# Scoring two attention heads at once in the two 64-row halves of the array, with shared two-bank units

**Trace summary.** The page is one execution under the profiler, slowest core; times in us unless marked ns, Lnnn a source line. Parts: engine busy times, 40 slices in busy tenths (PEclk is TensorE's granted clock), DMA queues, the critical chain, the costliest instruction groups (busy, mean ns, idle before and its releaser), DMA issues.

```text
span 552.8 us, 9510 instructions
## 1 busy us (share of the span) xinstructions
PE 462.6 (84%) x3141; PEld 207.2 (37%) x3141; DVE 374.0 (68%) x818; ACT 300.7 (54%) x602; POOL 132.7 (24%) x150
## 2 busy tenths in 40 slices
PE   4358499978898999899778999899868999998762
PEld 2134255554332344544322344444332323332231
DVE  5056366764698776747968876739977788855335
ACT  2104356535556778565356777556436677667420
POOL 2760220215003303302304304104222200103205
PEclk9998799979999999999989999999989999999977
DMA  1680041004110601300022403200100600000000
GB/s 46 89 136 7 11 78 29 2 4 79 40 39 4 104 15 31 70 20 2 4 61 40 78 2 52 63 6 2 40 5 22 94 1 2 1 2 2 20 0 20
DMA packets 23480, 18.25 MB, mean 33 GB/s; under 512 B 4040, under 2 KB 23192, under 8 KB 23432
## 3 DMA queue, kind: packets, MB, share of 16 engines
q1 hardware_dynamic: 22728, 16.64, 16.0%
q0 software_dynamic: 704, 0.99, 1.3%
HBM read 3.40 MB, written 1.05 MB: 8 GB/s over the span
## 4 chain that ended last, share of the span: by engine, by line
PE 57%; DVE 18%; issue 13%; ACT 5%; POOL 3%; DMA 2%; SPq 2%; POOLq 0%; DVEq 0%; ACTq 0%
PE heads_bank L772 13%; PE score_bank L755 11%; PE max_bank L717 10%; DVE row_max L883 10%; PE misc L662 3%; PE misc L621 3%; PE misc L615 2%; PE misc L671 2%; PE misc L738 2%; PE misc L632 2%; SPq L423 2%; PE max_bank L720 1%; ACT probs L1082 1%; DMA k_stack<-parts_k 1%; PE score_bank L758 1%
## 5 line engine op out<-in xcount | busy, mean ns | idle before, releaser
L883 DVE TENSOR_REDUCE row_max<-max_bank 128x1 f32<-128x512 f32 (+3 forms) x432 | 267.1, 665 | 126.7 <-PE max_bank L720 85.8
L1082 ACT ACTIVATE probs<-score_bank 128x512 f32<-128x512 f32 (+1 forms) x432 | 226.6, 588 | 120.0 <-PE score_bank L758 65.5
L717 PE MATMUL max_bank<-k_stack,q_stack 100*128 100x512 bf16 (+3 forms) x512 | 167.9, 351 | 22.7 <-DMA k_stack<-parts_k 13.5
L755 PE MATMUL score_bank<-q_stack,k_stack 100*128 100x512 bf16 (+3 forms) x512 | 164.0, 348 | 8.2 <-ACT probs L1082 3.9
L772 PE MATMUL heads_bank<-probs,v_ones 128*9 128x512 f32 (+3 forms) x1024 | 115.6, 521 | 0.4
L755 PEld LDWEIGHTS score_bank<-q_stack,k_stack 100*128 100x128 bf16 x512 | 49.9, 99 | 115.4 <-ACT probs L1082 58.1
L717 PEld LDWEIGHTS max_bank<-k_stack,q_stack 100*128 100x128 bf16 x512 | 50.6, 100 | 86.6 <-DVE row_max L883 46.4
L720 PE MATMUL max_bank<-mask_qk,ident_bf 128*128 128x128 bf16 x256 | 51.8, 227 | 0.0
L758 PE MATMUL score_bank<-mask_kq,ident_bf 128*128 128x128 bf16 x256 | 50.2, 223 | 0.0
L558 POOL TENSOR_SCALAR spikes<-membrane 128x512 bf16<-128x512 f32 x15 | 26.5, 1773 | 32.6 <-DVE membrane L990 32.6
L1086 ACT COPY heads_t<-heads_bank 128x512 f32<-128x512 f32 x32 | 18.8, 587 | 18.4 <-PE heads_bank L772 17.8
(11 more groups left out here) (178 smaller groups left out, 437.2 us busy)
## 6 DMA issues: line engine op xcount, KB each, us to landing
q_stack<-parts_q SPq DMA_DIRECT2D x48, 128.0 KB
k_stack<-parts_k SPq DMA_DIRECT2D x96, 64.0 KB
x_normed<-in_L_attn_x_dram SPq DMA_DIRECT2D x4, 256.0 KB, 3.7
x_added<-in_L_attn_x_dram SPq DMA_DIRECT2D x4, 256.0 KB, 3.4
out_dram<-result SPq DMA_DIRECT2D x4, 256.0 KB, 2.4
q_stack<-max_rows SPq DMA_DIRECT2D x32, 8.0 KB
q_stack<-zero_rows SPq DMA_DIRECT2D x8, 32.0 KB
raw_fc<-in_L_ffn_W_fc_dram POOLq DMA_DIRECT2D x1, 256.0 KB, 6.6
```

Of the source, the lines that this page charges most:

```text
L717: last = pe.matmul(bank[:, k * width:(k + 1) * width], q_stack[n][0:ROWS, pair, qb * P:(qb + 1) * P], k_stack[n][0:ROWS, pair, half, 0:wid ...
L755: last = pe.matmul(at, k_stack[n][0:ROWS, pair, half, kb * P:(kb + 1) * P], q_stack[n][0:ROWS, pair, first:TOKENS], start=True, stop=(l == 1))
L883: dve.tensor_reduce(to, scores, AX_X, ALU.max).then_inc(unit_read, 1)
L1082: act.activation(to, src, ACT.Exp).then_inc(tile_read, 1)
```

**Starting point.**

| | before |
|---|---|
| median of 3 executions | 552.34 us (551.94 to 555.1) |
| span of the profiled execution | 552.8 us, 9510 instructions |
| TensorE busy | 462.6 us (84%) |
| VectorE busy | 374.0 us (68%) |
| ScalarE busy | 300.7 us (54%) |
| GpSimd busy | 132.7 us (24%) |
| mean granted TensorE clock | 0.963 of full speed |
| chain that ended last | PE 57%, DVE 18%, issue 13%, ACT 5% |
| ScalarE exponentials (L1082) | 432 instructions, 226.6 us busy |
| key-side mask matmuls (L758) | 256 instructions, 50.2 us busy |

**Reference program.**

```python
x = x + L0_attn(layernorm(x))   # latent projections folded into q, k, v weights; causal, 16 heads of 8
x = x + L0_ffn(layernorm(x))    # one 128x128 weight rounded to 4 bits, a bias, a rank-16 addition
x = x + L1_attn(layernorm(x))   # q, k, v and output by circulant 128x128 weights; 16 heads of 8, no mask
x = x + L1_ffn(layernorm(x))    # square(relu(x W_fc)) W_proj, then 5 spiking steps, counted

# the core of each attention
attn = einsum('bqhd,bkhd->bhqk', q, k) / sqrt(8)
attn = softmax(where(causal, attn, -inf))          # no mask in layer 1
y = einsum('bhqk,bkhd->bqhd', attn, v)
```

**Patch.**

- A stack now holds the six products of one head in 48 rows of one half of the partitions (0 to 63) and those of a second head in the other half; the tile's maximum takes two rows more. One score of 100 rows becomes one of 48 or 50 rows, and the two heads of a pair stand in different halves of the array and write to different banks.
- The six separate banks become three pairs of two, shared by units and tiles in one order of fills (`fills_of`); a fill waits until the fill three before it has been read. VectorE's maximum and ScalarE's exponential read two banks with one instruction.
- The causal mask is added by four matmuls of 64 rows for each pair of heads and each side, instead of two of 128 rows.
- Two groups of heads accumulate in the bank of the products with v: each head has 18 columns of weights instead of 9, of which those of the other group are zero. The copy, the transpose and the reciprocal behind them are made once for two groups.
- The stacks are filled by 24 transfers instead of 19, and the loop of two turns is written out.

The core of the diff:

```diff
-TERM_ROWS = 2 * HEAD_DIM
-MAX_ROW = len(Q_PARTS) * TERM_ROWS
-ROWS = MAX_ROW + 4
...
+HALF = P // 2
+MAX_ROW = len(Q_PARTS) * HEAD_DIM
+ROWS = MAX_ROW + 2
...
+V_COLS = 2 * (HEAD_DIM + 1)
+COUPLES = GROUPS // 2
...
-    0: (((0, (0, 2, 1, 3)), (1, (0, 1)), (1, (2, 3))), ((2, (0,)), (2, (1,)), (2, (2,))),
-        ((2, (3,)), (3, (0,)), (3, (1,))), ((3, (2,)), (3, (3,)))),
-    1: tuple(tuple((qb, (j,)) for j in range(GROUP)) for qb in range(BLOCKS)),
+    0: (((0, (0, 1)), (1, (0, 1))), ((2, (0,)), (2, (1,))), ((3, (0,)),), ((3, (1,)),)),
+    1: tuple(((qb, (0,)), (qb, (1,))) for qb in range(BLOCKS)),
...
 TILES = {
-    0: (ONE_EACH, ONE_EACH, ((0, 1), (2, 3)), ((0, 1, 2, 3),)),
-    1: (ONE_EACH,) * BLOCKS,
+    0: (((0,), (1,)), ((0,), (1,)), ((0, 1),), ((0, 1),)),
+    1: (((0,), (1,)),) * BLOCKS,
 }
-SCORE_BANKS, MAX_BANKS = 3, 3
+SCORE_PAIRS = 3
...
+def fills_of(slot):
+    tiles = [("E", slot, t) for t in range(len(tiles_of(slot)))]
+    ahead = slot + LEAD
+    units = [("M", ahead, u) for u in range(len(units_of(ahead)))] if ahead < SLOTS else []
+    if len(tiles) >= len(units):
+        first, second = tiles, units
+    else:
+        first, second = units, tiles
+    out = []
+    while first or second:
+        if first:
+            out.append(first.pop(0))
+        if second:
+            out.append(second.pop(0))
+    return out
+FILLS = [("M", s, u) for s in range(LEAD) for u in range(len(units_of(s)))]
+for _s in range(SLOTS):
+    FILLS += fills_of(_s)
+FILL_AT = {f: k for k, f in enumerate(FILLS)}
...
-    if at == 1 and group > 0:
-        return [("heads", group - 1)]
+    if at == 1 and group > 0 and group % 2 == 0:
+        return [("heads", group // 2 - 1)]
...
-STACK_DMAS = len(Q_PARTS) + 2 * len(K_PARTS) + 1
+STACK_DMAS = 2 * len(Q_PARTS) + 2 * len(K_PARTS)
...
-    return [(chain, batch, "zero", 0, 0, 0)] + [
-        (chain, batch, t, part, term, half)
-        for t, of in (("q", Q_PARTS), ("k", K_PARTS)) for part in range(3)
-        for term in range(len(of)) if of[term] == part for half in range(1 if t == "q" else 2)]
+    return [(chain, batch, t, part, term, half)
+            for t, of in (("q", Q_PARTS), ("k", K_PARTS)) for part in range(3)
+            for term in range(len(of)) if of[term] == part for half in range(2)]
...
-        def prob_view(k, l, kb, j):
+        def prob_at(l, kb, jp, a):
             width = q_blocks(l, kb)[1]
-            return probs[k][:, j * width:(j + 1) * width]
...
-            def score_unit(slot, u, turn):
-                l, n = layer_of(slot), stack_of(slot)
-                g = slot // BLOCKS % GROUPS
-                qb, js = units_of(slot)[u]
-                count = turn * T_UNITS + UNITS_BEFORE[slot] + u
-                bank = max_banks[(UNITS_BEFORE[slot] + u) % MAX_BANKS]
+            def await_pair(at):
+                if at < SCORE_PAIRS:
+                    return
+                kind, slot, k = FILLS[at - SCORE_PAIRS]
+                if kind == "E":
+                    pe.wait_ge(tile_read, TILES_BEFORE[slot] + k + 1)
+                else:
+                    pe.wait_ge(unit_read, UNITS_BEFORE[slot] + k + 1)
+            def score_unit(slot, u):
+                l, n, group = layer_of(slot), stack_of(slot), slot // BLOCKS
+                qb, jps = units_of(slot)[u]
+                at = FILL_AT[("M", slot, u)]
+                banks = score_pairs[at % SCORE_PAIRS]
                 if slot % PHASE_SLOTS == 0 and u == 0:
-                    if slot == PHASE_SLOTS:
-                        pe.wait_ge(minus_loaded[1], 16 * 2)
-                    pe.wait_ge(stack_loaded[n], turn * STACK_DONE + (slot // (2 * PHASE_SLOTS) + 1) * STACK_DONE)
-                wait(pe, unit_read, count - MAX_BANKS + 1)
+                    pe.wait_ge(stack_loaded[n], (slot // (2 * PHASE_SLOTS) + 1) * STACK_DONE)
+                await_pair(at)
                 width = (qb + 1) * P if l == 0 else TOKENS
-                for k, j in enumerate(js):
-                    pair, half = 2 * g + j // 2, j % 2
-                    last = pe.matmul(bank[:, k * width:(k + 1) * width], q_stack[n][0:ROWS, pair, qb * P:(qb + 1) * P],
-                                     k_stack[n][0:ROWS, pair, half, 0:width], start=True, stop=(l == 1))
+                for k, jp in enumerate(jps):
+                    pair = pair_of(group, jp)
+                    for a in range(2):
+                        lo = HALF * a
+                        last = pe.matmul(banks[:, a, k * width:(k + 1) * width],
+                                         q_stack[n][lo:lo + MAX_ROW, pair, qb * P:(qb + 1) * P],
+                                         k_stack[n][lo:lo + MAX_ROW, pair, 0:width], start=True, stop=(l == 1))
                     if l == 0:
-                        last = pe.matmul(bank[:, (k + 1) * width - P:(k + 1) * width], ident_bf[:], mask_qk[:],
-                                         start=False, stop=True)
+                        end = (k + 1) * width
+                        for a in range(2):
+                            rows = slice(HALF * a, HALF * a + HALF)
+                            pe.matmul(banks[:, a, end - P:end], pick[rows, HALF:3 * HALF], mask_qk[rows, :],
+                                      start=False, stop=False)
+                        for a in range(2):
+                            rows = slice(HALF * a, HALF * a + HALF)
+                            last = pe.matmul(banks[:, a, end - HALF:end], pick[rows, 0:P], mask_qk[rows, 0:HALF],
+                                             start=False, stop=True)
                 last.then_inc(unit_full, 1)
...
-            def score_tile(slot, t, turn):
+            def score_tile(slot, t):
                 l, n = layer_of(slot), stack_of(slot)
                 group, kb = divmod(slot, BLOCKS)
-                g = group % GROUPS
-                index = TILES_BEFORE[slot] + t
-                bank = score_banks[index % SCORE_BANKS]
+                at = FILL_AT[("E", slot, t)]
+                banks = score_pairs[at % SCORE_PAIRS]
                 if kb == 0 and t == 0:
-                    pe.wait_ge(max_loaded[group % 2], turn * (16 * T_GROUPS // 2) + 16 * (group // 2 + 1))
-                pe.wait_ge(tile_read, turn * T_TILES + index + 1)
+                    if slot % PHASE_SLOTS == 0 and slot < 2 * PHASE_SLOTS:
+                        pe.wait_ge(minus_loaded[n], 16 * 2)
+                    pe.wait_ge(max_loaded[group % 2], 32 * (group // 2 + 1))
+                await_pair(at)
                 first, width = q_blocks(l, kb)
-                for k, j in enumerate(tiles_of(slot)[t]):
-                    pair, half = 2 * g + j // 2, j % 2
-                    at = bank[:, k * width:(k + 1) * width]
-                    last = pe.matmul(at, k_stack[n][0:ROWS, pair, half, kb * P:(kb + 1) * P],
-                                     q_stack[n][0:ROWS, pair, first:TOKENS], start=True, stop=(l == 1))
+                for k, jp in enumerate(tiles_of(slot)[t]):
+                    pair = pair_of(group, jp)
+                    for a in range(2):
+                        lo = HALF * a
+                        last = pe.matmul(banks[:, a, k * width:(k + 1) * width],
+                                         k_stack[n][lo:lo + ROWS, pair, kb * P:(kb + 1) * P],
+                                         q_stack[n][lo:lo + ROWS, pair, first:TOKENS], start=True, stop=(l == 1))
                     if l == 0:
-                        last = pe.matmul(at[:, 0:P], ident_bf[:], mask_kq[:], start=False, stop=True)
+                        begin = k * width
+                        for a in range(2):
+                            rows = slice(HALF * a, HALF * a + HALF)
+                            pe.matmul(banks[:, a, begin:begin + P], pick[rows, 0:P], mask_kq[rows, :],
+                                      start=False, stop=False)
+                        for a in range(2):
+                            rows = slice(HALF * a, HALF * a + HALF)
+                            last = pe.matmul(banks[:, a, begin:begin + HALF], pick[rows, HALF:3 * HALF],
+                                             mask_kq[rows, HALF:P], start=False, stop=True)
                 last.then_inc(tile_full, 1)
...
-            def times_v(slot, js, turn):
+            def times_v(slot):
                 l, n = layer_of(slot), stack_of(slot)
                 group, kb = divmod(slot, BLOCKS)
-                first, width = q_blocks(l, kb)
-                if js[0] == 0:
-                    pe.wait_ge(tile_read, turn * T_TILES + TILES_BEFORE[slot + 1] + SCORE_BANKS)
-                    if kb == 0:
-                        pe.wait_ge(heads_free, turn * T_GROUPS + group + 1)
-                for j in js:
-                    h = GROUP * (group % GROUPS) + j
-                    last = pe.matmul(heads_bank[32 * j:32 * j + HEAD_DIM + 1, first:TOKENS], v_ones[n][:, kb, h, :],
```

(182 more changed lines are left out.)

453 lines of the change are left out of this document (218 added, 235 removed).

**Outcome.** The edit cost 6.1% of the run time.

The changed kernel takes 586.46 us (585.89 to 587.22), against 552.14 us for the kernel before in the same runs: a ratio of 1.0613, with a 95% interval from 1.0566 to 1.0661. It is slower by 34.3 us.

The account below looks back on a forecast made before the run. TensorE, busy for 84% of the span, was taken to bound the kernel before; after, VectorE at about 335 to 345 us. The forecast divided rather than summed: 340 / 0.74 gives 460 us, range 425 to 515.

Parts of the forecast that it names:

- stacks must also be filled in shorter slots: Filling of the stacks: named beside VectorE's side steps as something that holds up the engines, with no time given.
- The halves do run together: Score matmuls on TensorE: if the two 64-row halves run at once, 332 us of scores fall to about 166.
- The strongest way to the other side: Halves don't run at once: scores 332 us, masks 150 to 200, near 630 us; slower by over 1% had 0.10.
- The masks: Mask matmuls on TensorE: four where there were two, half of them shorter, in pairs, staying near 102 us.
- TensorE at about 300 us of work: TensorE's total work after scores fall to about 166 us and masks stay near 102 us.
- VectorE at 335 to 345 us: VectorE becomes the bound: its 374 us fall through fewer maximum instructions and half of the reciprocals gone.
- 35 us off for fewer instructions: VectorE's maxima: instructions fall from 432 to 224 at 0.17 us each, columns stay, about 35 us less.
- 340 us of VectorE at 74% of the span gives 460: Whole kernel: VectorE reaches three quarters of the span, no more than TensorE's 84%, so 340 / 0.74 gives 460 us.

**Why the prediction was wrong.**

The forecast was 460 us, faster by a sixth; measured were 586.46 us, slower by 6.1% than 552.14.

**The main cause: the new layout of the stacks slows the transfers into them.** Each transfer writes 8 rows, next to one another after the change and every other partition before (for k). With that alone undone, rows six partitions apart, the changed kernel took 558.99 us: 27.5 of the 34.3 us lost. With that alone done to the k stacks of the kernel before, it took 573.78 instead of 552.47 us. The pace while stacks are filled was 65 GB/s with adjacent rows and 100 with the rows apart in the changed kernel; in the kernel before it was 109 as it stood and 69 with adjacent rows. So the first score matmul started at 47.1 us instead of 32.5, and five slots that waited for a stack, or for maxima queued behind one, took 46.5 us instead of 16.7. The Trainium skill, "SBUF — State Buffer", section "Door 1: The DMA port swizzle", says that the bandwidth of a transfer depends on how many ports its partitions reach, and that four neighbours share a port. The runs agree in direction: spreading the same rows raised 65 to 100 GB/s. By the 27.2 GB/s for a port that the same section of the Trainium skill gives, eight adjacent partitions, which reach two, would be an estimated 54 GB/s; the trace shows 65, and the measured figure counts.

The prediction named this ("stacks must also be filled in shorter slots") and gave it no time. That is the first step that failed: the change of layout was read as a change for TensorE alone, and the transfers were counted (24 for 19), but the rows that each of them writes were not looked at.

**The halves do run together: right.** Two score matmuls of 512 columns start within the 0.22 us that one took, and the scores fell from 331.9 to 186.5 us of busy time, near the 166 forecast. The strongest way to the other side, that the halves would run one after the other and end near 630 us, is not what happened. The Trainium skill, "TensorEngine Tiling (Array Packing)", section "Key Properties", says that different tiles execute matmuls in parallel; the trace agrees with those numbers. The masks were forecast near 102 us and took 112.3 in four groups.

**TensorE at about 300 us of work: wrong.** It was busy for 414.0 us. The fall of a group was subtracted from the busy time of the engine, but groups overlap: before, scores, masks and products with v add up to 549.5 us, on an engine busy for 462.6. A matmul of 0.38 us that starts 0.22 us after one of another group counts whole in its own. The products with v also rose from 115.6 to 131.1 us: the same eight matmuls took 1.05 us at full granted clock and 1.9 us at half, and the time at half clock rose from 43 to 142 us.

**VectorE at 335 to 345 us: mis-sized.** It was busy for 356.5. The forecast took 35 us off for fewer instructions. The maxima cost 252.0 us, not about 232: one over two banks of 512 columns takes 1206 ns of busy time, nearly twice the 634 ns for one bank, so that halving the instructions took off 15 us, not 35.

**340 us of VectorE at 74% of the span gives 460: the step that failed most.** VectorE reached 61%, less than its 68% before. With the rows apart, and the loads of later weights put off behind the first stacks, the 128 slots still took 471.3 us against 475.0 before, at little more than half the score work: the five slots named above 30.8 us instead of 16.7, the other 123 440.5 instead of 458.3. That is a gain of 17.8 us where the forecast had counted on some 90 in all. A plain second-layer slot took 2.8 us before, which is eight score matmuls at 0.22 us and 1.05 us of products with v, TensorE's own work; after, it takes the same 2.8 us, and TensorE waits in it. VectorE's maxima, four of one bank before and two of two banks after, fill 2.5 of the 2.8 us, so that no order of TensorE could have taken more than 0.3 us off such a slot. What keeps these 0.3 us is this: three pairs allow three fills; the next waits until ScalarE or VectorE has read one (1.0 or 1.2 us), and the products with v stand in TensorE's order beside that wait. With the products in three places, before the second two fills, after them, and between third and fourth, such slots stayed at 2.8 to 3.0 us and the kernel at 558 to 559 us (with the rows apart). That three pairs are what holds these slots is read from the waits and not shown by a run: no kernel with more pairs was run. Slots with side steps kept their length too (5.1 us before and after in the last slot of phase 2).

**The clock** is not the main cause: with the rows apart the time at half clock was still 129 us, against 142 in the changed kernel and 43 before, and 27.5 us had come back. It isn't free either: where the granted clock was half, a plain second-layer slot took 4.1 us instead of 2.8 (with the rows apart, from 456 us on). In the kernel with the rows apart and the weights put off, matmuls of zeros in TensorE's idle time brought the mean granted clock from 0.892 back to 0.961, near the 0.963 of the kernel before, and the kernel took 578.14 us instead of 557.81. Their cost and the clock's gain are both in that figure; how much the clock alone costs stays open.

**What remains open:** with the rows apart the kernel is still 1% slower than before, and the two places where that shows are again transfers. The first exponential started at 49.7 us, against 43.4, even with the weights put off, since then the first maxima waited 6.8 us for their transfer. And three of the five slots, in phases 0, 1 and 6, still took 25.1 us instead of 11.0, with waits of 1.8, 6.3 and 4.1 us for a k stack; before, the one such wait among the slots was 2.7 us. Whether the 24 transfers instead of 19 (0.66 us of issue each), the other order of units and tiles or their place in the queue does this was not tested.

**What to carry to other kernels.**

When a tile is laid out anew for TensorE, look at each transfer that fills it: which partitions one transfer writes, at what GB/s, and who waits for the last one. Before a forecast divides one engine's busy time by a share of the span, write down the loop of one plain slot, with its buffers, the order of the engine that issues it and the engine that is next to full in it; an engine that is freed only helps if that loop gets shorter. Busy times of groups overlap, and their falls can't be taken off the busy time of the engine.

**What the runs showed of the hardware.**

Transfers of 64 KB from 64 partitions into eight adjacent ones ran at 65 to 69 GB/s and took 0.58 to 0.59 of the DMA engines' time; into every other partition they ran at 109 GB/s with 0.56, and into partitions six apart at 100 GB/s with 0.34, where the issue at 0.66 us each set the pace. With 290 matmuls of zeros in TensorE's idle time the time at half clock fell from 122 to 47 us, and the kernel became 20 us slower. A row maximum over two banks in one instruction saves little over two of one bank: 1206 ns of busy time (192.9 us for 160) against twice 634.
